# Attention's table writes issued by ScalarE on its own DMA queue instead of by SyncE

**Profiler page.** One profiled execution on the slowest core, in us unless ns is written; L12 is line 12 of the kernel. 1 busy time (PEld: TensorE's weight loads), 2 busy tenths in 40 slices (PEclk: granted clock), 3 DMA queues, 4 the chain that ended last, 5 costly groups with the idle time before them and its releaser, 6 DMA issues. The chain is left out here.

```text
span 4808.0 us, 91708 instructions
## 1 busy us (share of the span) xinstructions
PE 4480.5 (93%) x30068; PEld 3212.5 (67%) x30068; DVE 3471.2 (72%) x9116; ACT 2664.8 (55%) x5083; POOL 1837.8 (38%) x4431
## 2 busy tenths in 40 slices
PE   6999999699999999999999999999999997883599
PEld 5777777367677767677777767777777775673466
DVE  3333333288898988988988888889989886776511
ACT  1222222267777777777777777777777773441121
POOL 1222222244444444444444444444444442330032
PEclk9999999799999999999999999999999998885599
DMA  5888888899999999999999999999999995662033
GB/s 166 280 280 280 278 278 282 267 403 390 394 394 394 395 393 394 390 395 393 396 391 393 395 394 392 393 394 396 393 394 395 394 383 181 211 204 85 9 93 83
DMA packets 610802, 1540.33 MB, mean 320 GB/s; under 512 B 50723, under 2 KB 270291, under 8 KB 544723
## 3 DMA queue, kind: packets, MB, share of 16 engines
q1 hardware_dynamic: 601430, 1523.26, 85.1%
q0 software_dynamic: 6144, 8.52, 1.0%
q10 hardware_dynamic: 2816, 3.41, 0.3%
HBM read 753.82 MB, written 781.21 MB: 319 GB/s over the span
## 5 line engine op out<-in xcount | busy, mean ns | idle before, releaser
L984 ACT ACTIVATE a_probsT<-a_ps_m_t 128x512 f32<-128x512 f32 x2048 | 1227.5, 607 | 826.4 <-PE a_ps_m_t L924 826.4
L1046 DVE CUSTOM_DVE_ANT_1 a_scored<-a_ps_m_s,a_bias 128x512 f32<-128x512 f32 x2048 | 1399.5, 683 | 294.0 <-PE a_ps_m_s L915 281.5
L924 PE MATMUL a_ps_m_t<-a_ident,a_scored 128*128 128x128 f32 x8192 | 1256.7, 276 | 0.5 <-ACT a_probsT L984 0.5
L924 PEld LDWEIGHTS a_ps_m_t<-a_ident,a_scored 128*128 128x128 f32 x8192 | 934.9, 141 | 433.2 <-DVE a_scored L1053 431.2
L978 ACT ACTIVATE a_skew_in<-a_ps_m_tab 128x512 f32<-128x512 f32 x2048 | 1126.3, 615 | 62.9 <-PE a_ps_m_tab L901 37.4
L1053 DVE TENSOR_SCALAR a_scored<-a_scored,a_top_of 128x512 f32<-128x512 f32 x2048 | 1033.8, 525 | 0.0
L870 POOL TENSOR_SCALAR_AFFINE_SELECT a_bias<-a_bias 128x128 f32<-128x128 f32 (+2 forms) x2560 | 966.3, 404 | 35.1
L861 POOL COPY a_bias<-a_high 128x128 f32<-128x128 f32 (+1 forms) x1024 | 365.1, 386 | 1564.0 <-DMA a_bias<-d_skew 1564.0
L915 PE MATMUL a_ps_m_s<-a_ident,a_bias 128*128 128x128 f32 x5120 | 895.3, 273 | 0.0
L915 PEld LDWEIGHTS a_ps_m_s<-a_ident,a_bias 128*128 128x128 f32 x5120 | 688.9, 141 | 178.0 <-issue 1.2
L911 PE MATMUL a_ps_m_s<-a_stack 128*128 128x512 bf16 x2048 | 777.7, 380 | 0.9 <-DVE a_top_of L1046 0.5
(11 more groups left out here) (192 smaller groups left out, 3549.7 us busy)
## 6 DMA issues: line engine op xcount, KB each, us to landing
d_skew<-a_skew_in SPq DMA_DIRECT2D x512, 1024.0 KB, 8.3
a_bias<-d_skew SPq DMA_DIRECT2D x512, 896.0 KB, 9.3
a_stack<-d_stack SPq DMA_DIRECT2D x256, 512.0 KB, 10.0
p_xt<-in_xT SPq DMA_DIRECT2D x31, 2048.0 KB, 10.4
d_stack<-p_extra SPq DMA_DIRECT2D x64, 512.0 KB, 3.2
d_ctx<-a_ctx_sb SPq DMA_DIRECT2D x128, 256.0 KB, 8.7
d_stack<-p_part_q SPq DMA_DIRECT2D x64, 384.0 KB, 3.0
d_stack<-p_part_k SPq DMA_DIRECT2D x64, 384.0 KB, 3.6
```

The costliest lines, as they stand in the source:

```text
L924: mm = pe.transpose(m_t[:, k % 2, t * P:(t + 1) * P], scored[:, hh % SCORED, t, k * P:(k + 1) * P], ident[:])
L984: nc.scalar.activation(turned_at(hh // GH, hh % GH, k), m_t[:, k % 2], ACT.Exp, scale=SCALE).then_inc(turned, 1)
L1046: nc.vector.tensor_tensor_reduce(split(scored[:, hh % SCORED, t]), split(m_s[:, t % 2]), extra, 1.0, -3.0e38, ALU.add, ALU.max, top_of[:, ...
```

**Timings so far.**

| | before |
|---|---|
| time, median of 3 runs | 4811.66 us (4803.9 to 4813.41) |
| profiled execution, time / span | 4809.79 us / 4808.0 us |
| busy, whole span: PE / DVE / ACT / POOL | 93% / 72% / 55% / 38% |
| DMA of a step: write `d_skew<-a_skew_in` | 1,024 KB, 8.3 us from issue to landing (median; 6.6 to 10.6) |
| read `a_bias<-d_skew` | 896 KB, 9.3 us (median) |
| `a_stack<-d_stack`, every second step | 512 KB, 10.0 us (median) |
| `d_ctx<-a_ctx_sb`, every fourth step | 256 KB, 8.7 us (median) |
| queue q1 / q10, share of 16 engines' span | 85.1% / 0.3% |

**Computes.**

```python
h = einsum('bhid,oi,od->bho', x, weighted_sum, weight)          # (32, 512, 256)
h = h + attention(layernorm(h))                                 # below
h = h + experts(layernorm(h))                                   # 8 experts, 512 tokens each

# attention, 16 heads of 16, positions in 64 logarithmic buckets (span 128):
scores = q @ k.T / scale
pos_k, pos_q = re @ Wpk + bpk, re @ Wpq + bpq                   # re: layernorm of rel_emb
c2p = take_along_axis(q @ pos_k.T, rel + SPAN) / scale
p2c = take_along_axis(k @ pos_q.T, -rel + SPAN) / scale         # swapped to q, k
probs = softmax(scores + c2p + p2c)
ctx = (probs @ v) @ Wo + bo
```

**Patch.** The function `write_tables` moves from SyncE's program to ScalarE's. SyncE's call in the loop goes; ScalarE calls it behind its exponent for t == 2, so after the four parts of the table (t == 0 and 1) and, every fourth step, after the context copy. The same bytes go to the same places, and the same semaphores are waited for and raised. The first six writes, ahead of the loop, stay with SyncE.

```diff
--- before.py
+++ after.py
@@ -817,9 +817,6 @@
                         if not (last and g >= NS):
                             settled(sp, s_done, QT * n, passed)
                             load_stack(b + g // NS, g % NS)
-                    if not (last and hh + LEAD >= NH):
-                        write_tables(n + LEAD, (hh + LEAD) % NH, hh + LEAD)
-
                     if hh == TURN + GH and not early(b, hh, NH):
                         settled(sp, pv_done, n - hh, passed)
                         load_values(b, 1)
@@ -989,6 +986,12 @@
                 after(act, ctx_out, 16 * (NG * b + g))
                 nc.scalar.activation(ctx_sb[:, g % 2], m_ctx[:], ACT.Identity).then_inc(ctx_kept, 1)
 
+            def write_tables(n, hh, par):
+                u, slot = par % 2, par % RING
+                settled(act, tab_kept, 4 * (n + 1), passed)
+                act.dma_start(bass.AP(scratch, slot * P * PITCH, [[PITCH + 1, P], [1, 2 * ROW]]),
+                              skew_in[:, u].rearrange("p w t x -> p (w t x)")).then_inc(skew_out[u], 16)
+
             load_tabs(act, 1)
             for m in range(LEAD):
                 for part in range(4):
@@ -1005,6 +1008,8 @@
                         if t < 2 and not (last and m >= NH):
                             for part in (2 * t, 2 * t + 1):
                                 keep_tables(n + LEAD, m, part)
+                        if t == 2 and not (last and m >= NH):
+                            write_tables(n + LEAD, m % NH, m)
 
             peeled(act, B, body, EACH)
             for lag in range(TURN, 0, -1):
```

**Effect.** Slower: a run takes 1.6% more time than it did.

The kernel takes 4886.94 us (median of 4 runs, 4872.58 to 4892.12) where it took 4809.93 (4803.9 to 4813.41): ratio 1.0161, 95% interval 1.0147 to 1.0175. The change costs about 77 us. The profiled execution took 4872.58 us, its span is 4870.8 us; it is the fastest of the four, so its rows show 62.8 us of loss against the profiled execution of before.

A forecast was written before the change was run, and what follows sets the result against it. TensorE and the DMA engines, both full in attention, were taken to bound the kernel. 4811.7 us, minus 0 to 35 us of waits, plus about as much in new ones, gave 4809 us, between 4780 and 4845 in 8 of 10 cases.

The forecast's parts named there:

- Both limits, TensorE and the DMA, lie within a per cent of each other: In attention, TensorE is busy 198.74 of 200 us and the DMA share is 1.01 at 393 GB/s.
- the DMA's waits can return at most 35 us: Over attention's 512 steps, VectorE's and ScalarE's waits caused by DMA total 35 us; without them, about 4777 us.
- As the engines stay full, waits only change places and the pace stays that of the bytes: In attention, 0 to 35 us of waits go and about as much in new ones comes, giving 4809 us.
- The reads "may land later": In attention, reads share the DMA engines with the write once it has its own queue, and may land later.
- strongest way to a slower kernel: Later reads or a late-freed write buffer add 0.1 us to each of 512 steps: 51 us, 4863 us; slower 0.27.
- The write is issued 0.56 to 0.86 us later: Each attention step's table write waits behind ScalarE's exponent, 0.56 us later, about 0.3 more where a context copy stands between.
- The table buffer's slack is used up, and a sooner landing wins it back: Of 0.9 us left before the written buffer is refilled, the change takes 0.6 to 0.9; its own queue returns that.
- The issue on ScalarE costs nothing: Issuing the write takes ScalarE an estimated 0.33 us, ahead of its idle time of about 1.4 us a step.

**Why the prediction was wrong.**

**What happened.** The main cause is the second queue, in the way it was filled: the writes went to it, and the reads of the bias were left behind stack loads, context stores and values in a queue that now shares the DMA engines with the writes. That it is the queue and not a later issue is shown by two kernels. With the write on ScalarE's queue one exponent earlier, no later behind the copies than before, the kernel took 4883.19 us; with the write on SyncE's one queue but 0.67 us later, 4819.81 us. Some reads land late: up to 15.2 us instead of 11.3, at an unchanged median of 9.4, and those behind stack, values and context land in 12.6 us instead of 9.9. GpSimd takes a late read late, VectorE waits for GpSimd (175.6 us instead of 24.6 in 2800 us of attention), TensorE for VectorE, and 460 heads pass where 472 did. The kernel lost 77 us. With the reads alone on the second queue, and everything else on the first, it took 4808.34 us and the longest read 11.4 us. With the writes on the second queue but the stack load in two even halves it took 4851.75 us, and with the context store moved over to the writes as well 4817.73 us. The halves on a single queue changed nothing (4807.86 us).

**Both limits, TensorE and the DMA, lie within a per cent of each other, and the DMA's waits can return at most 35 us: held.** When the reads' lateness was removed, in the arrangement with only reads on the second queue, VectorE's wait for GpSimd was 2.1 us and the time 4808.34. So even the 35 us were not there to be had: TensorE was busy 2778.80 of 2800 us against 2776.97 before.

**"As the engines stay full, waits only change places and the pace stays that of the bytes": this is the step that failed.** In the sum it stands as new waits of about the 0 to 35 us that old ones return; they cost 77 us instead. The engines did stay full (the queues' share went from 100.9% to 100.0%), but the rate fell from 394 to 384 GB/s: a busy engine moved 23.9 KB a microsecond instead of 24.3. A full share is therefore no fixed rate. And equal bytes do not mean equal waits: a read is issued only when the scores that used its slot are taken, and in the kernel before it landed 7.9 to 11.3 us later, which was in time for nearly every head. One that is early returns nothing, and one that is late can stop VectorE. How much of the 77 us is late reads and how much the lower rate of busy engines is not shown. The two moved together in every arrangement, and why the packets took longer stays open.

The Trainium skill has a rule that bears on this, in "DMA: Bandwidth & Descriptors", section "Queues, rings and completion order": each DMA engine takes turns between the queues that have work, a packet at a time. This case's runs agree in direction: the stack load ahead of a read costs nothing on one queue (halving it: 4807.86 against 4807.17 us), and beside a second queue halving it brought the loss from 77 to 45 us. By the profile's counts a packet of the writes' queue holds 7.3 KB on average and one of the queue with the reads 2.8 KB; with only the reads on the second queue theirs hold 3.4 KB and the others 4.2. If a turn is one such packet, an estimate from that rule and these counts, the writes got 2.6 bytes for each byte of the reads' queue in the changed kernel, and the reads 0.8 for each byte of the writes' queue in the other. No run varied the packets alone, so this is an estimate and not shown. The same page says, under "Issuing engines are not separate DMA queues", that issuing from several engines saves only the issue time; here the rate indeed never rose above the 394 GB/s of one queue, and the measured price of the second was up to 1.65%.

**The reads "may land later": named, and priced too low.** The prediction's strongest way to a slower kernel was later reads, or a table buffer that comes free too late, at 0.1 us a step, which gave 4863 us. The direction was right, and the reads were the carrier; it cost 77 / 512 = 0.15 us a step. The range ended at 4845, since the waits were believed to balance.

**The write is issued 0.56 to 0.86 us later: wrong.** In the trace after it goes out 0.03 us behind the end of the table's last copy, as it did from SyncE. The program order behind an exponent does not hold it until that exponent ends. Where a semaphore really made SyncE wait for the exponent (0.67 us later), 12.6 us were lost.

**The table buffer's slack is used up, and a sooner landing wins it back: half right.** The slack was not used, as the write was not later; the landing did come sooner, 7.7 us instead of 8.3, and ScalarE's wait for the buffer fell from 8.0 to 3.4 us. The reads' mean landing rose from 9.4 to 9.9 us.

**The issue on ScalarE costs nothing: held.** It takes 0.33 us and the exponent behind it still starts after 0.27 us of idle time. The idle time it falls into was put at 1.4 us a step; by the busy time of before, 146.08 of 200 us, it is 1.6.

What stays open: besides the division of the 77 us, why the rate is full with only reads on the second queue although writes share with reads there too. SyncE's stack loads also stand behind the writes instead of behind the reads in that arrangement; the two were not taken apart. Nor was the side effect of the change tested by itself: context stores and values go out up to 4 us earlier, right behind the stack load.

**What to carry to other kernels.**

In this kernel, with the DMA engines full, a second queue never added rate; it changed what lands when, and could lower the rate. If one is used at all, the arrangement that did no harm here had the transfer with the least slack alone on it and the bulk together on the other. Look at the longest landing of that transfer and not only at its median, and ask what stands ahead of it in its queue in the uneven steps. Read GB/s beside the DMA share: the share stayed full here while the rate fell.

**What the runs showed of the hardware.**

- A DMA issue placed behind an activation in ScalarE's program went out while that activation still ran: the exponent from 2403.29 to 2403.89, the issue at 2403.32. It followed the end of the table's last copy by 0.03 us in all 460 writes of 1100 to 3900 us, so only the semaphore of the copies held it.
- Two queues at 62.3% and 38.8% of the engines' time moved 394 GB/s, the same as one queue at 100.9%. At 57.7% and 42.3%, with the writes alone on the second queue, they moved 384 GB/s. So two queues need not cost rate, and which transfers are on them decides whether they do.
